# Spreading the units of w_down between the first tiles of a quantized feed-forward kernel

### What does this kernel compute?

```python
def mx_linear(x, w):
    return jnp.einsum('bsh,oh->bso', mx_qdq(x), mx_qdq(w))

# conditioned mix: att from a small perceptron of the condition, K = 8 experts
agg_w = jnp.einsum('bk,koi->boi', att, weight[..., 0])
c = jnp.einsum('boi,bih->boh', agg_w, x) + (att @ bias_k)[:, :, None]
# feed-forward on c, with a residual; x is 128 x 32 x 512, the hidden width 1376
g = mx_linear(c, w_gate)
u = mx_linear(c, w_up)
out = x + mx_linear(silu(g) * u, w_down)
```

### What does the change do?

The order of units is changed: one unit of w_down stands ahead of each of the tiles 0 to 3, where all four stood ahead of tile 0. The down product of a tile runs five tiles behind the gate and up products in place of four; the last three tiles keep theirs. The loops of the engines are adjusted for their first turns.

```diff
-BEHIND = 4
+BEHIND = 5
...
-UNITS = ([("w", 0), ("w", 1), ("w", 2), ("w", 3), ("w", 4), ("x", 0), ("w", 5), ("d", 0), ("d", 1), ("d", 2),
-          ("d", 3)] + [("t", t) for t in range(TILES)])
+UNITS = ([("w", 0), ("w", 1), ("w", 2), ("w", 3), ("w", 4), ("x", 0), ("w", 5), ("d", 0), ("t", 0), ("d", 1),
+          ("t", 1), ("d", 2), ("t", 2), ("d", 3)] + [("t", t) for t in range(3, TILES)])
...
-DOWNS = {j: [j - BEHIND] for j in range(BEHIND, TILES - 3)} | {TILES - 2: [TILES - 7], TILES - 1: list(range(TILES - 6, TILES))}
+DOWNS = {j: [j - BEHIND] for j in range(BEHIND, TILES - 1)} | {TILES - 1: list(range(TILES - 6, TILES))}
...
-            for p in range(HEAD + 3, LASTP + 1):
-                turn(p - 3)
+            for p in range(HEAD, LASTP + 1):
+                if p >= HEAD + 3:
+                    turn(p - 3)
...
-            scales(HEAD + 1)
-            for p in range(HEAD + 2, LASTP + 1):
+            for p in range(HEAD + 1, LASTP + 1):
...
-                widen(p - 2)
+                if p - 2 >= HEAD:
+                    widen(p - 2)
...
-            maxima(HEAD + 1, *span(HEAD + 1))
             scale_down(HEAD - 1)
-            for p in range(HEAD + 2, LASTP + 1):
+            for p in range(HEAD + 1, LASTP + 1):
                 kind, t = UNITS[p]
                 if p - 3 >= HEAD:
                     scale_down(p - 3)
-                round8(p - 2)
+                if p - 2 >= HEAD:
+                    round8(p - 2)
                 if kind == "t":
                     gate(t, 0)
```

### What does the profiler show before the change?

The page is one execution under the profiler, slowest core; times in us unless marked ns, Lnnn a source line. Parts: engine busy times, 40 slices in busy tenths (PEclk is TensorE's granted clock), DMA queues, the critical chain, the costliest instruction groups (busy, mean ns, idle before and its releaser), DMA issues.

```text
span 309.9 us, 4211 instructions
## 1 busy us (share of the span) xinstructions
PE 253.1 (82%) x1412; PEld 119.4 (39%) x1412; DVE 246.4 (79%) x280; ACT 208.5 (67%) x345; POOL 159.2 (51%) x109
## 2 busy tenths in 40 slices
PE   2452020779699999999999999999999999999945
PEld 1350000333244444444435444444444444444411
DVE  5897997696998688788878887888688888787801
ACT  3689997466777876776686678776866676676500
POOL 1732553644445556646664666466555555655400
PEclk9995555798999999999999999999999999999978
DMA  7999999997678697959895997559686975963591
GB/s 231 316 216 274 239 211 259 207 307 153 154 139 227 105 210 134 229 103 236 146 235 97 234 234 99 97 99 233 103 95 102 235 121 106 255 130 65 102 197 68
DMA packets 94175, 54.28 MB, mean 175 GB/s; under 512 B 81561, under 2 KB 82075, under 8 KB 94043
## 3 DMA queue, kind: packets, MB, share of 16 engines
q1 hardware_dynamic: 89540, 46.48, 65.5%
q0 software_dynamic: 4032, 7.34, 17.4%
q10 hardware_dynamic: 582, 0.20, 0.3%
HBM read 25.57 MB, written 15.73 MB: 133 GB/s over the span
## 4 chain that ended last, share of the span: by engine, by line
PE 57%; DVE 12%; DMA 11%; ACT 7%; SPq 6%; issue 5%; POOL 1%; DVEq 0%; ACTq 0%; POOLq 0%
PE G L785 20%; PE U L785 19%; PE Y L800 11%; PE CP L800 7%; DVE am L629 6%; DMA S<-in_L_ffn_w_up_dram 5%; DMA QT<-q 4%; ACT CX L490 4%; DVE q L658 3%; SPq L314 3%; DMA XT<-q 2%; DVE S L664 2%; ACT S L505 2%; SPq L271 1%; SPq L284 1%
## 5 line engine op out<-in xcount | busy, mean ns | idle before, releaser
L785 PE MATMUL G<-wT,QT 128*128 128x512 bf16 x336 | 118.7, 357 | 4.5 <-DMA QT<-q 3.4
L785 PE MATMUL U<-wT,QT 128*128 128x512 bf16 x336 | 118.3, 357 | 0.0
L258 POOL TENSOR_TENSOR S<-S,inv 128x1376 f32<-128x1376 f32 (+2 forms) x34 | 83.8, 2465 | 20.3 <-DVE q L643 12.5
L664 DVE TENSOR_TENSOR S<-S,U 128x512 f32<-128x512 f32 (+1 forms) x96 | 60.4, 632 | 36.6 <-ACT S L505 36.5
L505 ACT ACTIVATE S<-G 128x512 f32<-128x512 f32 (+1 forms) x96 | 52.8, 552 | 48.2 <-PE U L785 48.1
L258 POOL TENSOR_TENSOR S<-CX,inv 128x512 f32<-128x512 f32 x28 | 29.1, 1041 | 87.9 <-DVE q L643 75.1
L465 ACT ACTIVATE q<-q 128x1888 bf16<-128x1888 fp8e4 (+2 forms) x40 | 67.9, 1698 | 5.2 <-DMA XT<-q 2.1
L629 DVE TENSOR_REDUCE am<-S 128x43 f32<-128x1376 f32 (+1 forms) x34 | 55.3, 1627 | 3.6 <-DMA S<-in_L_ffn_w_up_dram 2.5
L658 DVE TENSOR_TENSOR q<-q,sc 128x1888 bf16<-128x1888 bf16 (+4 forms) x43 | 49.7, 1156 | 3.7 <-ACT q L465 3.2
L785 PEld LDWEIGHTS G<-wT,QT 128*128 128x128 bf16 x336 | 32.7, 97 | 45.6 <-DVE S L664 7.5
L800 PE MATMUL Y<-wdT,QT 128*128 128x512 bf16 (+1 forms) x176 | 43.0, 395 | 4.6 <-DMA QT<-q 4.6
(11 more groups left out here) (89 smaller groups left out, 193.5 us busy)
## 6 DMA issues: line engine op xcount, KB each, us to landing
X<-in_x_dram SPq DMA_DIRECT2D x32, 256.0 KB, 5.3
out_dram<-yo POOLq DMA_DIRECT2D x28, 256.0 KB, 4.1
stage<-in_L_ffn_w_down_dram SPq DMA_DIRECT2D x4, 688.0 KB, 5.2
stage<-in_L_ffn_w_gate_dram SPq DMA_DIRECT2D x3, 512.0 KB, 5.4
stage<-in_L_ffn_w_up_dram SPq DMA_DIRECT2D x3, 512.0 KB, 6.6
yo<-in_x_dram SPq DMA_DIRECT2D x1, 1024.0 KB, 5.6
out_dram<-yo SPq DMA_DIRECT2D x4, 256.0 KB, 2.3
S<-in_L_ffn_w_gate_dram SPq DMA_DIRECT2D x1, 512.0 KB, 13.4
```

What stands on the lines that cost most here:

```text
L258: return eng.tensor_tensor(groups(scaled(p, g0, g1)), groups(values(p, g0, g1)), inv[:, p % 2, g0:g1].unsqueeze(2).broadcast_to([P, g1 - g ...
L664: dve.tensor_tensor(hidden(t, s), hidden(t, s), U[s][:, 0:SLICES[s]], ALU.mult).then_inc(mul_r, 1)
L785: last = pe.matmul(bank[:, 0:w], xk, wT[:, m * DC + k, OFF[s]:OFF[s] + w], start=(k == 0), stop=(k == DC - 1))
```

### How fast was the old version?

| | |
|---|---|
| median of 3 runs | 315.47 us (312.63 to 316.09) |
| the profiled execution: time, span | 311.94 us, 309.9 us |
| TensorE (PE) busy | 253.1 us, 82% of the span |
| VectorE (DVE) busy | 246.4 us, 79% |
| ScalarE (ACT) busy | 208.5 us, 67% |
| GpSimd (POOL) busy | 159.2 us, 51% |
| chain that ended last, by engine | PE 57%, DVE 12%, DMA 11%, ACT 7% |
| PE waits for the transposed first rows (XT) | 15.7 us, once |
| PE waits for transposed hidden values, down product | 4.6 us, once |

### Did it help?

Run time went up by 4.3%.

The changed kernel took 328.19 us (median of 4, 326.08 to 331.87) where the kernel before took 314.18 us (median of 4, 312.63 to 316.09): a ratio of 1.043, with a 95% interval of 1.037 to 1.050. The medians lie 14.0 us apart; the interval of the ratio stands for 11.6 to 15.7 us.

A forecast was written before the change was run, and what follows sets the result against it. From about 56 to 90 us, quantizing by VectorE, ScalarE and GpSimd was to give way to a TensorE bound. Plus 9.3 us at the fifth pass and 1 to 4 us for the last w_down unit, summed as 11.5, gave 327 us (319 to 333).

The forecast's parts named there:

- idle time of TensorE at the start isn't won back: From 103 to 133 us TensorE is busy 29.60 of 30 us, so idle time added ahead of it stays lost.
- w_down work which was free before comes behind the gate of tile 0: VectorE stands at that gate from about 49 to 60 us; 9.1 us of maxima, roundings and scalings come behind it.
- The chain: Ahead of tiles 1 to 3: w_down rounding, GpSimd's scaling up (1.05 + 2.51 us for tile 0), tile rounding, next gate.
- The third mix was to come 4.6 us later: By the durations of the detour, the third mix starts near 73.4 us instead of 68.78.
- The fifth pass was to come 9.3 us later: The fifth gate/up pass waits for the gate of tile 3, near 93.4 us where it started at 84.1.
- The last w_down unit: It arrives about when the first down wants it, which adds 1 to 4 us.
- The larger distance: Downs five tiles behind in place of four: the sum names no cost for it; the tail keeps its order.
- The sum of 11.5 us: Total predicted loss over the kernel, plus 11.5 us, for a forecast of 327 us.
- The way to a faster kernel: Rival: VectorE follows TensorE more tightly, tile 0 comes early, giving 311 us; chance 0.03 of faster by over 1%.
- the two idle stretches: TensorE's idle time before the change: 1.95 us ahead of the third mix, 2.79 us between 78 and 88 us.

### Why was the prediction right, and what it mis-sized?

The main cause is the order of the units: with one w_down unit between two tiles, a tile has to go from its maximum through ScalarE's scales and GpSimd's scaling up to its rounding before VectorE may gate the next tile. The gates of tiles 0 to 3 then stand 11 to 12 us apart, 34.4 us in all, where they took 21.5 us, and TensorE waits for them: 6.5 us ahead of the third mix and 6.3 us ahead of the fifth gate/up pass. With the order of the units changed alone the kernel took 332.88 us, 1.069 times the kernel before (1.057 to 1.082); with the distance of the downs changed alone it took 314.85 us, 1.011 times (1.001 to 1.021).

- **That idle time of TensorE at the start isn't won back** held: behind about 122 us TensorE is full in both kernels, and the wait ahead of the last downs was 4.6 us before and 4.5 us after. What is lost in the first tiles is lost for the whole kernel.
- **That w_down work which was free before comes behind the gate of tile 0** held: VectorE was idle for 12.57 us ahead of that gate, where it had done this work. It was said to cost both as an amount, 9.1 us, and as a chain. The amount is the smaller part. A kernel that leaves out VectorE's maximum, rounding and scaling down for 42 of the 43 groups of three w_down units took 323.57 us, still 1.034 times the kernel before (1.029 to 1.040). The third mix waited the same 6.51 us in it, and the 9.8 us between two gates were filled one behind the other by the tile's gates and maxima, its scales beside the rounding of a w_down unit, its scaling up and its rounding, while VectorE had 2.30 us to spare. How the rest divides between GpSimd's scaling up and the order of ScalarE's program stays open: with the gates moved ahead of the rounding, VectorE waited 1.50 us for ScalarE instead, and the time was 327.17 us. No kernel was measured that keeps VectorE's work and frees it of the chain.
- **The chain was forecast by its links**: rounding of w_down unit 0, 3.56 us of GpSimd, rounding of the tile, gate. The trace shows just these, in this order, with ScalarE's scales of the tile ready at the same time as that rounding (70.59 and 70.61 us). Its size was close. The third mix was to come 4.6 us later, and counted from the second gate/up pass it came 4.6 us later (11.3 us in place of 6.8). The fifth pass was to come 9.3 us later, and from the second pass to the fifth it took 31.9 us in place of 22.1, which is 9.8 us more. Counted from the first pass it is 11.3 us (39.4 in place of 28.1), but 1.5 us of that is the first pass, which ran longer at the lower clock in this execution. One piece that was not forecast is that VectorE's scaling down of a w_down unit runs into GpSimd's scaling up and takes 2.77 us in place of 0.88.
- **The last w_down unit was to cost 1 to 4 us**: TensorE waited 2.15 us for it. The larger distance of the downs is what keeps that small, since with four tiles the same wait was 6.78 us.
- **The larger distance was given no cost**, and this is the term that the sum lacked. Alone it lengthened the time behind the fifth pass from 225.8 to 227.6 us, and the kernel took 314.85 us, 1.011 times the kernel before (1.001 to 1.021), at the edge of what can be measured. In the profiled execution of the changed kernel the 15.0 us behind the second pass are then 9.8 of the chain, 2.15 of the last w_down unit, 1.8 of the distance, and about 1.3 us behind the fifth pass that no run explains. The sum of 11.5 us held only the first two, with 9.3 and about 2.2 us, so that the measured 14.0 us lay above it, well inside the forecast's range of 319 to 333 us.
- **The way to a faster kernel**, that tile 0 comes early and the two idle stretches vanish, didn't occur. Counted from the first pass tile 0 was scaled down 20.3 us on, where it was 23.3 us before, but by then no pass was waiting for tile 0: the fifth waited for the gate of tile 3.

TensorE's lower clock looks like a cause of the changed kernel's time and is none. Behind both waits the granted clock was 0.50, the level of 1.2 GHz, after stretches in which TensorE had done nothing. The Trainium skill, "TensorE: Matmul & The Clock Gate", section "Part 1: The HAM clock gate", says that an idle TensorE is put at half its clock and a busy one at the full clock; the trace agrees, with 1.00 in the passes just ahead of the waits and 0.50 behind them. But with both waits filled with matmuls the clock stayed at 1.00 and the kernel took 328.47 us, as long as without, and 31.9 us from the second pass to the fifth, as without. In a stretch that VectorE's chain bounds, a faster pass only waits longer. Where TensorE bounds, the same clock does cost: in a kernel with only the last w_down unit behind tile 0, the sixth pass came out of a wait of 3.22 us at 0.50 and took 7.6 us in place of 4.6, and VectorE waited for it. That kernel took 322.33 us, 1.027 times the kernel before (1.007 to 1.047).

### What carries over to other kernels?

In a software pipeline (the stages of several units run at once, each a fixed number of units apart) whose distances are counted in units, another kind of unit put between tiles shortens every distance in tiles: here "round two units back" meant the tile before last and came to mean the last tile, so GpSimd's 3.56 us came to stand between one gate and the next. Count the distances again, in the units that the bounding engine waits for, before units are interleaved. And work that fills an engine's wait ahead of the first tile is free where it stands; moved behind that tile it competes with the chain that feeds the engine that bounds the kernel.

### What did the hardware show that was not expected?

A VectorE multiplication of two SBUF tensors that starts while GpSimd multiplies doesn't slow down, it waits. The scaling down of a w_down unit took 0.88 us by itself and 2.77 us beside GpSimd, which ended at 74.26 us with VectorE ending at 74.98, 0.72 us behind it. It is plainest in the kernel that leaves out all but one group of three w_down units on VectorE. There the scaling down (L665) is of 32 elements, and took 0.17 us at 101.27 us with GpSimd idle:

```profile
78.17 1.29 DVE L665 TENSOR_TENSOR q<-q,sc 128x32 bf16<-128x32 bf16 x1 [2.30 <-ACT q L465]
...
87.33 2.19 DVE L665 TENSOR_TENSOR q<-q,sc 128x32 bf16<-128x32 bf16 x1 [1.39 <-ACT q L465]
...
101.27 0.17 DVE L665 TENSOR_TENSOR q<-q,sc 128x32 bf16<-128x32 bf16 x1
```

The GpSimd operations beside the first two ended at 79.43 and 89.49 us (86.99 + 2.50), and these ended at 79.46 and 89.52 us, 0.03 us later, however long they had waited. The Trainium skill, "SBUF — State Buffer", section "Who interferes with whom", says that a VectorE instruction with two SBUF inputs contends with a GpSimd instruction that reads SBUF, for a port pair that one holds for a whole instruction; these rows agree, and GpSimd's own 2.50 us didn't change. The cost on the chain was small, about 0.7 us in a period, since the rounding behind it had to wait for GpSimd in any case.
